# Dense attention cores: probability-value products for one pair of heads in every step, not four heads in every second

### What does this kernel compute?

```python
attn = jnp.einsum('bqc,bkc->bqk', q * SCALE, k)
attn = (attn.reshape(-1, H, W, H, W) + rel_h[:, :, :, :, None] + rel_w[:, :, :, None, :]).reshape(-1, N, N)
attn = jax.nn.softmax(attn, axis=-1)
out = jnp.einsum('bqk,bkc->bqc', attn, v)
```

### What does the change do?

The group's products are split by pair. `mix_pair` runs in every step from the fourth on, on the pair whose scores were formed two steps earlier, and tells ScalarE after the second pair of a group, in the same even step as before. `turn` stays in the odd steps. Waits, buffers, PSUM areas and the other engines' programs are the same.

```diff
+    def pair_at(i, s):
+
+        return (i, s - 3) if s >= 3 else (i - 1, s - 3 + PAIRS)
...
-                if not peeled or s >= 4:
+                if not peeled or s >= 3:
+                    mix_pair(*pair_at(i, s))
+                if s % 2 == 1 and (not peeled or s >= 5):
                     j, g = quad_at(i, s)
-                    if s % 2 == 0:
-                        mix_quad(j, g)
-                    else:
-                        turn(j * GROUPS + g)
+                    turn(j * GROUPS + g)
                 if not peeled or s >= 1:
                     score(i * PAIRS + (s - 1), (s - 1) % PAIRS)
 
-            def mix_quad(j, g):
-                if g < 2:
-                    pe.wait_ge(v_set, 2 * j + (g + 1))
-                need(pe, mix_sb, j * GROUPS + g)
-                for h in range(GH * g, GH * (g + 1)):
+            def mix_pair(j, t):
+                g = t // 2
+                if t % 2 == 0:
+                    if g < 2:
+                        pe.wait_ge(v_set, 2 * j + (g + 1))
+                    need(pe, mix_sb, j * GROUPS + g)
+                for h in range(2 * t, 2 * t + 2):
                     pe.wait_ge(exp_done, j * HEADS + (h + 1))
                     for k in range(2):
                         ins = pe.matmul(ps[32 * (h % 4):32 * (h % 4 + 1), 6, 0:IMG_TOK], net.v_stage[:, k, h, :],
                                         net.probs_t[h // 2 % 3][:, h % 2, k, :], start=(k == 0), stop=(k == 1))
-                ins.then_inc(mixed_ps, 1)
+                if t % 2 == 1:
+                    ins.then_inc(mixed_ps, 1)
...
-            mix_quad(IMGS - 1, GROUPS - 2)
+            mix_pair(IMGS - 1, PAIRS - 3)
             score(last - 1, PAIRS - 1)
             turn(IMGS * GROUPS - 2)
-            mix_quad(IMGS - 1, GROUPS - 1)
+            mix_pair(IMGS - 1, PAIRS - 2)
+            mix_pair(IMGS - 1, PAIRS - 1)
```

### What does the profiler show before the change?

One profiled execution on the slowest core, in us unless ns is written; L12 is line 12 of the kernel. 1 busy time (PEld: TensorE's weight loads), 2 busy tenths in 40 slices (PEclk: granted clock), 3 DMA queues, 4 the chain that ended last, 5 costly groups with the idle time before them and its releaser, 6 DMA issues. The chain is left out here.

```text
span 717.9 us, 13405 instructions
## 1 busy us (share of the span) xinstructions
PE 669.9 (93%) x4608; PEld 583.6 (81%) x4608; DVE 373.9 (52%) x882; ACT 278.8 (39%) x571; POOL 209.2 (29%) x212
## 2 busy tenths in 40 slices
PE   4999889999989999899999999999999989899997
PEld 2456869979969999866777889999998687778886
DVE  6765530353464335657887565325345768766011
ACT  4311421451334543453555423353522535454222
POOL 2833000131102443120753017363451036330000
PEclk9999999999999999999999999999999999999999
DMA  3702154190063653258864145887722798620632
GB/s 104 170 8 53 30 143 107 50 212 1 4 183 104 181 146 82 58 117 215 243 187 85 21 129 168 211 186 173 170 28 51 176 229 232 156 56 2 150 110 71
DMA packets 90283, 86.20 MB, mean 120 GB/s; under 512 B 21601, under 2 KB 78132, under 8 KB 90216
## 3 DMA queue, kind: packets, MB, share of 16 engines
q1 hardware_dynamic: 79064, 70.16, 37.2%
q0 software_dynamic: 9872, 14.40, 10.6%
q10 hardware_dynamic: 1296, 0.98, 0.5%
HBM read 61.28 MB, written 24.35 MB: 119 GB/s over the span
## 5 line engine op out<-in xcount | busy, mean ns | idle before, releaser
L2551 POOL DMA_INDIRECT sum_scratch<-area,f_row_index x45 | 70.7, 1572 | 107.8 <-DVE area L2458 86.4
L2198 PE MATMUL psum<-w,area 128*112 128x192 f32 (+1 forms) x576 | 96.4, 326 | 0.0
L2198 PEld LDWEIGHTS psum<-w,area 128*112 128x112 f32 (+1 forms) x576 | 93.5, 184 | 0.0
L300 PE MATMUL psum<-ident 128*128 128x128 f32 x702 | 87.2, 277 | 3.4 <-PEq L1367 1.3
L300 PEld LDWEIGHTS psum<-ident 128*128 128x128 f32 x702 | 82.7, 192 | 7.1 <-issue 5.8
L2326 DVE TENSOR_TENSOR q_parts<-w,q_parts 128x1536 fp32r<-128x1536 f32 x15 | 26.4, 1759 | 78.4 <-ACT q_parts L2254 78.3
L900 DVE TENSOR_REDUCE neg_max<-psum 128x4 f32<-128x1024 f32 x48 | 58.6, 1221 | 15.1 <-PE psum L798 14.3
L948 POOL TENSOR_TENSOR shift<-ident,neg_max 128x256 fp32r<-128x256 f32 x48 | 38.1, 793 | 64.4 <-DVE neg_max L900 54.7
L810 PE MATMUL psum<-q_parts,k_parts 128*128 128x256 f32 x192 | 52.5, 306 | 0.2
L811 PE MATMUL psum<-shift,ones_r 128*128 128x256 f32 x192 | 48.5, 285 | 0.0
L2282 ACT ACTIVATE area<-psum,b 128x384 f32<-128x384 f32 x48 | 27.9, 582 | 49.2 <-PE psum L2182 49.2
(11 more groups left out here) (286 smaller groups left out, 1383.2 us busy)
## 6 DMA issues: line engine op xcount, KB each, us to landing
w<-in_f_w_dram SPq DMA_DIRECT2D x32, 576.0 KB, 4.6
w<-in_f_w_dram SPq DMA_DIRECT2D x16, 384.0 KB, 5.1
w<-in_f_w_dram SPq DMA_DIRECT2D x32, 192.0 KB, 5.7
q_parts<-q_scratch SPq DMA_DIRECT2D x32, 192.0 KB, 3.6
q_scratch<-area SPq DMA_DIRECT2D x18, 192.0 KB, 2.3
q_parts<-q_scratch SPq DMA_DIRECT2D x32, 96.0 KB, 2.9
k_parts<-k_scratch SPq DMA_DIRECT2D x42, 64.0 KB, 3.5
sorted_scratch<-zeros POOLq DMA_DIRECT2D x1, 2412.0 KB, 16.4
```

The lines of the kernel that those rows point to most:

```text
L300: pe.matmul(net.psum[:, bank, 0:P], net.ident[:, :], net.ident[:, :], start=True, stop=True)
L2198: ins = pe.matmul(out, x.hidden[:, fc, R * c:R * (c + 1)], net.w2[:, b, fc, :], start=(fc == 0), stop=(fc == FCH - 1))
L2551: pool.indirect_dma_start(net.sum_dram[:, :], bass.IndirectOffsetOnAxis(ap=row_index[0:size, b, c:c + 1], axis=0), x.y[0:size, b, c, :], N ...
```

### What were the times without the change?

| What | Value |
|---|---|
| Time, median of 3 runs (range) | 723.55 us (721.57 to 728.97) |
| Profiled execution: time, span | 719.72 us, 717.9 us |
| TensorE products busy | 669.9 us (93%) |
| TensorE weight loads busy | 583.6 us (81%) |
| VectorE / ScalarE / GpSimd busy | 373.9 / 278.8 / 209.2 us |
| Mean granted clock of TensorE | 0.997 of full speed |

### What happened to the run time?

The kernel now needs 1.5% more time.

The changed kernel takes 733.34 us (median of 4 runs, 732.47 to 735.65), the kernel before beside it 722.56 us: a ratio of 1.0153 with a 95% interval of 1.0105 to 1.0201. It is slower by 1.5%, 10.8 us.

What follows compares the result with a forecast made beforehand. The prediction took TensorE's queue to bound the attention cores: 24.5 us of added work less 11 us absorbed by idle time gives +13.5 us, so 723.5 becomes 737 us, 8 times in 10 between 729 and 743 us.

Steps and rivals of the forecast that it cites:

- TensorE's queue sets the pace in the cores: Inside both attention cores TensorE's queue bounds the time; two steps take 4.71 us, with 24 such periods.
- A pair needs four rounds of 0.22 us, as four heads do: Products of probabilities and values: a pair fills two of four column groups, so about 1.0 us per pair in every step.
- The strongest way to the other side: Four heads share something: pair about 0.5 us, 0.3 us less per period, about 716 us; faster by over 1%: 0.07.
- +1.02 us per two steps, 24 times, 24.5 us in all: Added TensorE work in the attention cores: about 1.02 us more in each of 24 mixing periods, 24.5 us in all.
- 11 us absorbed by idle time: Of 15.7 us that weight loads idle in front of the looks, 11 us were counted as absorbing the added work.

### Why the direction and the range held, and which sizes were off

"Block" is here the products of probabilities and values that stand together in TensorE's queue, and a round is one record in each group of 32 columns that they use. The main cause of the slowdown is shown: with a pair in every step, the products of a pair write 2 x 32 of the array's 128 columns, so half of the array stands empty, and a pair lasts as long as four heads side by side did (1.00 us against 1.02 us). With the changed kernel's steps and waits kept, and only each pair spread over all four column groups, the kernel took 717.9 us and not 733.3 us. With the old steps kept, and only the look products put between the two pairs of a group, it took the same 733.3 us. Whether products of one column group run one after another because they share the columns of the array or because they write the same PSUM addresses is not settled.

- **TensorE's queue sets the pace in the cores.** Right. The cores grew by 6.58 and 5.21 us, 11.8 us together, and the medians by 10.8 us.
- **A pair needs four rounds of 0.22 us, as four heads do.** Right. With each pair on four groups the block fell from 1.00 to 0.57 us: 0.43 us for two rounds. With four adjacent heads on two groups of 64 columns it rose from 1.02 to 1.93 us: 0.91 us for four. The Trainium skill, "TensorE: Matmul & The Clock Gate", Part 3, "Packing small matmuls — row/col tiling", says that the array can be addressed in tiles of 32 x 32 and that several small matmuls then run concurrently in it. The traces agree: 16 records in 1.02 us in four groups, 8 in 1.00 us in two.
- **The strongest way to the other side**, a pair at about 0.5 us because the four heads share something. It fell: a pair took 1.00 us.
- **+1.02 us per two steps, 24 times, 24.5 us in all.** Off in both factors, and the two misses cancel. The last group of each core still has its two pairs adjacent, so there are 22 further blocks and not 24. And the step that gained a block grew by more than the block. In the kernel before it ran like this:

```profile
353.96 0.64 PE L798 MATMUL psum<-k_parts,q_parts 128*128 128x256 f32 x4
354.44 0.38 PE L818 MATMUL psum<-ident,mix_chan 128*128 128x128 f32 x2
354.58 0.36 PE L810 MATMUL psum<-q_parts,k_parts 128*128 128x256 f32 x1
354.78 0.28 PE L811 MATMUL psum<-shift,ones_r 128*128 128x256 f32 x1
...
355.49 0.28 PE L811 MATMUL psum<-shift,ones_r 128*128 128x256 f32 x1
```

Its work took from 353.96 to about 355.61 (the last start and one spacing of 0.12 us), 1.65 us, and now it takes 2.79 us, 1.14 us more. Of the 0.14 us beyond the block's 1.00 us, 0.09 us lie ahead of it: the four look products fill 0.48 us (353.96 to 354.44), but the block follows 0.57 us after the look (352.10 to 352.67). The other 0.06 us lie behind it: the transposes and the first score product take 0.40 us (353.67 to 354.07), before 0.34 us (354.44 to 354.78). The Trainium skill, "TensorEngine Tiling (Array Packing)", Key Properties, says that changing the tiling mode drains TensorE. The two gaps agree with that, 0.09 and 0.06 us. So the further work is 22 x 1.14 = 25.1 us, against the 24.5 us of the forecast.

- **11 us absorbed by idle time.** This is the term that was mis-sized: the two cores grew by 11.8 us, so 25.1 - 11.8 = 13.3 us were absorbed. Of the 1.14 us of a period, 0.31 us fell into the wait for the maximum. The other step lost 0.14 us, mostly because its block now follows 0.57 us after the start of the look and not 0.67 us, as it did after an idle stretch. That leaves 1.14 - 0.31 - 0.14 = 0.69 us, and the trace has 0.70 us. Times 22 these are 6.8 and 3.1 us. A further 3.5 us were longer steps of the kernel before in the second image and at the start of the third, part of them waits for keys (the step from 363.72 to 366.42 took 2.70 us and the one from 609.81 to 613.67 3.86 us, elsewhere 1.96 us); the changed kernel has 2.61 and 2.79 us there as elsewhere. The first three steps of the cores were 0.5 us shorter. That is 13.9 us, 0.6 us too much, as behind the last separated pair of each core there is no look that waits. The forecast counted idle time in front of the looks only, and left out that the other step gets shorter.

The net forecast was +13.5 us. The cores grew by 1.7 us less: 2.3 us more were absorbed, and 0.6 us more work was added. The medians differ by another 1.0 us less, 10.8 us. The measured interval, 1.0105 to 1.0201 of 722.56 us, reaches from 7.6 to 14.5 us, so the miss of the whole isn't clear of noise; the sizes above come from one trace of each kernel.

The runs also part the change into its two effects. Two steps take 4.71 us before, 4.55 us with a pair in every step on four groups, and 5.41 us with a pair on two groups. Spreading the products evenly over the steps wins 0.16 us per two steps (ratio 0.9935 for the whole kernel, which leaves out the addition of its partial sums), because the wait for the maximum has work in it; the half-empty array costs 0.86 us. The first is real, and the second is five times as large.

### What carries over to other kernels?

Before small products are split over more steps, look at which partitions they write: small products that follow one another in the queue and write different groups of 32 partitions shared the array here, and a pair that left the block took nothing off its length (1.02 us with four heads, 1.00 us with two). Price a block by the fullest column group (records in it times the spacing of its starts) plus the change of shape, not by the number of products, and count for how many blocks the neighbours really part. Where smoothing a queue is the aim, keep every piece as wide as the array, here by parting the keys and not the heads (the partial sums then have to be added, which the run of 717.9 us left out).

### What did the runs show of the hardware?

Products in different column groups don't start in program order. In the kernel before the program gives all eight records of the first pair (`x_wide`) ahead of those of the second (`area`). Yet two records of `x_wide` start at 351.88, two of `area` at 351.91, and the next two of `x_wide` only at 352.12. At the end of a core of the changed kernel, where the last two pairs stand next to each other, the overlap comes back by itself:

```profile
406.00 0.42 PE L851 MATMUL psum<-area,v_stage 128*32 128x256 f32 x2
406.12 0.41 PE L851 MATMUL psum<-x_wide,v_stage 128*32 128x256 f32 x1
406.24 0.39 PE L851 MATMUL psum<-area,v_stage 128*32 128x256 f32 x2
```

The second pair (`x_wide`) starts 0.12 us after the first (`area`), between the first pair's rounds, and not behind them. The sixteen records take 1.59 us here (406.00 to 407.59), as in the kernel before (396.85 to 398.44). And a round isn't longer for wider groups: with 64 columns a record's weight load took 137 ns in place of 110 ns, and the block of eight rounds took 1.93 us, 0.91 us more than the block of four.
